# A fused two-layer decoder: ScalarE instead of VectorE copies the attention heads' sums out of bank 6

### What does this kernel compute?

```python
def _L1_attn_ref(x, w_q, w_k, w_v, w_o):
    q = jnp.einsum('bsd,hqd->bhsq', x, w_q)
    k = jnp.einsum('bsd,hqd->bhsq', x, w_k)
    v = jnp.einsum('bsd,hvd->bhsv', x, w_v)
    scores = jnp.einsum('bhsq,bhtq->bhst', q, k)
    causal = jnp.triu(jnp.ones((s, s), dtype=bool), k=1)
    masked = jnp.where(causal, -jnp.inf, scores)
    weights = jax.nn.softmax(masked / jnp.sqrt(jnp.float32(dq)), axis=-1)
    out = jnp.einsum('bhst,bhtv->bhsv', weights, v)
    cat = out.transpose(0, 2, 1, 3).reshape(b, s, -1)
    return jnp.einsum('bsf,df->bsd', cat, w_o)

x = x + _L0_attn_ref(_layernorm(x), ...)
x = x + _L0_xattn_ref(_layernorm(x), ctx, ctx, ...)
x = x + _L0_ffn_ref(_layernorm(x), ...)             # 8 experts, each picks its tokens
x = x + _L1_attn_ref(_layernorm(x), w_q, w_k, w_v, w_o)
x = x + _L1_xattn_ref(_layernorm(x), ctx, ...)      # 16 heads of 8, the top 32 of 77 scores
x = x + _L1_ffn_ref(_layernorm(x), Wr, Wg, Wu, Wd)  # 8 experts, the top 2 of each token
```

### Which lines change?

The function that copies the sum, with its two waits and its signal, moves from VectorE's stream to ScalarE's, and the copy becomes an activation with the function Copy. In ScalarE's stream it stands first in the step after the one in which TensorE made the sum, ahead of the copies of q and k, of v, and of the exponentials of step U+2, also after double steps. The last copy stands ahead of the first copy of the expert weights. TensorE's stream is the same.

```diff
@@ VectorE @@
-            def evac_cat(j):
-                dve.wait_ge(av_ps, j + 1)
-                if j % NP == 0 and j:
-                    dve.wait_ge(wo_ps, j // NP)
-                dve.tensor_copy(catT[:, j % NP, :], ps[:, 6, 0:2 * P]).then_inc(cat_ready, 1)
-
             for U in range(NU):
                 n, r = piece_of(U)
-                for j in range(4 * NP - 1):
-                    if U == FIRST[j + 1] + 1 and not double_step(U - 1):
-                        evac_cat(j)
                 if U + 2 < NU:
                     row_max(U + 2)
...
                 if double_step(U):
-                    for j in range(4 * NP - 1):
-                        if U == FIRST[j + 1]:
-                            evac_cat(j)
                     eight(n, 3)
                     remove(n, 3)
...
-            evac_cat(4 * NP - 1)
@@ ScalarE @@
+            def evac_cat(j):
+                act.wait_ge(av_ps, j + 1)
+                if j % NP == 0 and j:
+                    act.wait_ge(wo_ps, j // NP)
+                act.activation(catT[:, j % NP, :], ps[:, 6, 0:2 * P], ACT.Copy).then_inc(cat_ready, 1)
+
             for U in range(NU):
                 n, r = piece_of(U)
                 spare = ps[:, 7, 0:2 * P]
+                for j in range(4 * NP - 1):
+                    if U == FIRST[j + 1] + 1:
+                        evac_cat(j)
                 for j in range(3, 4 * NP):
                     if U == FIRST[j] - 3:
                         evac_qk(j, 4)
...
             four = ps[:, 4, 0:2 * P]
+            evac_cat(4 * NP - 1)
             for b in range(E):
                 evac_f(b, 0, F_BANKS[b % 2][0])
```

### What did one profiled run look like?

The page is one execution under the profiler, slowest core; times in us unless marked ns, Lnnn a source line. Parts: engine busy times, 40 slices in busy tenths (PEclk is TensorE's granted clock), DMA queues, the critical chain, the costliest instruction groups (busy, mean ns, idle before and its releaser), DMA issues.

```text
span 607.1 us, 12163 instructions
## 1 busy us (share of the span) xinstructions
PE 535.3 (88%) x3982; PEld 421.5 (69%) x3982; DVE 411.4 (68%) x2225; ACT 293.7 (48%) x726; POOL 223.1 (37%) x227
## 2 busy tenths in 40 slices
PE   4888779996999899989999879969889999899997
PEld 2565347874666566768678656668667778899997
DVE  3666865543534598776698998974967798744543
ACT  2334213326765566674763646543774655222221
POOL 5016820003433364563553655550634433340000
PEclk9999799999999999999988989986999999899999
DMA  4600102404000000000000000001520000010000
GB/s 127 188 1 15 53 14 76 150 1 157 3 1 1 0 2 2 2 1 3 1 2 1 2 3 2 1 1 53 192 65 6 18 15 19 18 33 1 27 1 10
DMA packets 23050, 19.17 MB, mean 32 GB/s; under 512 B 2048, under 2 KB 18508, under 8 KB 22989
## 3 DMA queue, kind: packets, MB, share of 16 engines
q1 hardware_dynamic: 22477, 17.36, 9.4%
q0 software_dynamic: 512, 1.05, 0.6%
HBM read 15.38 MB, written 3.01 MB: 30 GB/s over the span
## 4 chain that ended last, share of the span: by engine, by line
PE 56%; DVE 23%; ACT 8%; issue 7%; POOL 4%; DMA 1%; DVEq 0%; POOLq 0%; ACTq 0%
PE ps L1793 48%; DVE wk L1165 5%; PE ps L2183 4%; DVE top L1155 3%; DVE nmax L1101 3%; ACT w_mem L1555 2%; DVE sel_mem L994 1%; ACT prT L1562 1%; PE ps L2245 1%; POOL xs_dram L770 1%; DVE bn L825 1%; DVE xn L838 1%; DVE sel_mem L1289 1%; DVE xn L1128 1%; PE ps L1805 1%
## 5 line engine op out<-in xcount | busy, mean ns | idle before, releaser
L1165 DVE MATCH_REPLACE8 wk<-top,wk 128x77 f32<-128x77 f32 x384 | 80.5, 224 | 0.0
L1101 DVE TENSOR_REDUCE nmax<-ps 128x2 f32<-128x256 f32 (+1 forms) x64 | 51.2, 820 | 37.7 <-PE ps L1793 35.8
L687 POOL TENSOR_TENSOR w_mem<-w_mem,rinv 128x256 f32<-128x256 f32 (+3 forms) x44 | 53.1, 1218 | 51.4 <-DVE rinv L1107 50.8
L1289 DVE TENSOR_TENSOR sel_mem<-gr,ps 128x512 f32<-128x512 f32 x47 | 32.2, 686 | 48.8 <-ACT gr L1736 48.0
L1155 DVE MAX8 top<-wk 128x8 f32<-128x77 f32 x384 | 58.0, 223 | 0.0
L1736 ACT ACTIVATE gr<-ps 128x512 f32<-128x512 f32 x47 | 28.0, 596 | 61.0 <-PE ps L1793 61.0
L1793 PE MATMUL ps<-cat_mem 64*128 64x512 f32 (+7 forms) x272 | 53.1, 470 | 1.5 <-ACT cat_mem L1539 1.5
L1555 ACT ACTIVATE w_mem<-ps,nmax 128x128 f32<-128x128 f32 (+3 forms) x88 | 44.4, 519 | 12.0 <-DVE nmax L1101 11.9
L716 POOL TENSOR_SCALAR wk<-wk 128x616 f32<-128x616 f32 x16 | 28.0, 1753 | 56.6 <-DVEq L1169 56.2
L1793 PE MATMUL ps<-prT,cat_mem 128*64 128x128 f32 x640 | 44.0, 286 | 1.8 <-DVE x L1190 1.3
L611 POOL TENSOR_TENSOR rstd<-var_eps,minus_half 128x4 f32<-128x4 f32 x8 | 8.2, 1025 | 95.0 <-DVE var_eps L831 94.9
(11 more groups left out here) (346 smaller groups left out, 1371.0 us busy)
## 6 DMA issues: line engine op xcount, KB each, us to landing
w_mem<-in_L_ffn_W_dram SPq DMA_DIRECT2D x12, 256.0 KB, 3.1
f_mem<-in_L_ffn_Wg_dram SPq DMA_DIRECT2D x8, 256.0 KB, 2.7
f_mem<-in_L_ffn_Wu_dram SPq DMA_DIRECT2D x8, 256.0 KB, 3.1
f_mem<-in_L_ffn_Wd_dram SPq DMA_DIRECT2D x8, 256.0 KB, 3.9
sel_mem<-in_L_ffn_W_dram SPq DMA_DIRECT2D x4, 256.0 KB, 4.7
xs_dram<-zero SPq DMA_DIRECT2D x1, 960.0 KB, 6.1
ys_dram<-f_mem SPq DMA_DIRECT2D x15, 64.0 KB, 1.5
xs<-xs_dram SPq DMA_DIRECT2D x3, 256.0 KB, 3.4
```

What stands on the lines that cost most here:

```text
L687: pool.tensor_tensor(pr[s][:, :, at:at + n], pr[s][:, :, at:at + n], rinv[:, i % 8, :].unsqueeze(2).to_broadcast([P, 2, n]), ALU.mult)\
L1101: dve.tensor_reduce(nmax[:, i % 8, :], ps[:, 2 * s:2 * s + 2, at:at + (c + 1) * P], X, ALU.max, negate=True).then_inc(nmax_ready, 1)
L1165: dve.match_replace(wk[q][:, t, h, :], top[q][:, t, h, 8 * r:8 * r + 8], src[:, t, h, :], GONE).then_inc(top_step, 1)
L1289: dve.tensor_tensor(hg[s][:, :], gr[s][:, :], ps[:, 2 * s + 1, :], ALU.mult)\
```

### What were the times without the change?

| | |
|---|---|
| time, median of 3 runs | 611.92 us (611.89 to 613.57) |
| profiled execution: its own time, its span | 608.84 us, 607.1 us |
| busy in the span | PE 535.3 us (88%), DVE 411.4 us (68%), ACT 293.7 us (48%), POOL 223.1 us (37%) |
| chain that ended last, by engine | PE 56%, DVE 23%, ACT 8%, issue 7%, POOL 4% |
| the copies L1113 | 32, 406 to 426 ns each, started from 156.8 to 411.3 us |
| waits of PE matmuls for L1113, 156 to 420 us | 2.8 us, 2 times, longest 2.7 us |
| idle time of VectorE ahead of L1113 | 19.0 us, 11 times, ended by PE |

### Faster or slower?

The edit hardly moved the run time (-0.47%).

The changed kernel takes 609.83 us (median of 22 runs, 604.81 to 611.5) against 610.94 us for the kernel before in the runs beside them. The two medians lie 1.1 us apart, the means (608.66 and 611.07 us) 2.4 us. The ratio on record is 0.9953, with a 95% interval of 0.993 to 0.9976: faster by 0.47%, or 2.9 us of 610.94 us. The profiled execution took 610.07 us, its span 608.3 us. That one is no shorter than the 607.1 us of before; the next rows say why.

What follows compares the result with a forecast made beforehand. The prediction took TensorE to bound the first three quarters of the attention and VectorE to be full from about 338 to 400 us; -4 - 1 - 0.5 + 2 = -3.5 us gave 608.4 us, range 604.0 to 611.6 us.

Steps and rivals of the forecast that it cites:

- About 4 us where VectorE is full, eleven copies: From about 338 to 400 us, eleven copies each hold the chain for 0.33 to 0.34 us or more: about 4 us gained.
- TensorE's wait of 2.7 us for a copy gives 1 us: At 360.25 us, behind 2.43 us of normalising, ScalarE would make the copy earlier: 1 us gained.
- Two or three copies between 206 and 245 us give 0.5 us: Between 206 and 245 us, where the chain also passes through the top-32 rounds, two or three copies gain 0.5 us.
- ScalarE pays 2 us at five places: Between 170 and 290 us, an added 0.38 us copy ahead of chained exponentials shows in full at perhaps five places: 2 us lost.

### Why was the prediction right, and where its steps were not?

The forecast was 608.4 us from 611.92 us, a ratio of 0.994; measured were 609.83 us and a ratio of 0.9953 (0.993 to 0.9976). The side and the size were right. That the size came out so near is in part luck. The sum had 4 us, 1 us and 0.5 us of gain and 2 us of cost; the runs show 1.0 us, nothing beyond it, 0.33 us and no cost, and 1.0 us of gain that the sum did not have. So 4.2 us of gain too much stood against 3.0 us too little.

**The main cause.** The gain comes from five of the 32 copies, those that VectorE made where VectorE set the pace: at 304, 345, 360, 370 and 403 us of the kernel before. Each of the first four held everything behind it by the 0.33 us between its start and the start of VectorE's next instruction, the last by 1.0 us, and together they give 2.3 us, or 0.38%, within the measured interval of 0.24% to 0.70%. With these five copies alone on ScalarE the kernel took 607.9 us against 612.13 us, a ratio of 0.9935 (0.9896 to 0.9973), and its trace runs at one distance, within 0.2 us, from that of the whole change to the end; with the other 27 alone it was 0.998 (0.9944 to 1.0016), with none of the five steps. VectorE was freed of 13.7 us of work; the other 11 us or so of it shortened nothing and became idle time of VectorE.

**"About 4 us where VectorE is full, eleven copies."** The prediction let eleven copies between 338 and 400 us hold the chain by 0.33 us each. The mechanism was right and the count wrong. From item 24 on (an item is a pair of heads on 256 tokens) each item takes two steps, so only five copies stand between 338 and 400 us (345, 360, 370, 381 and 393 us), and the last two were not on the chain, since VectorE waited for TensorE right behind them, by 0.08 and 0.94 us. The term is 3 x 0.33 = 1.0 us. The wait behind the copy at 393 us, in the kernel before:

```profile
394.19 1.23 DVE L1101 TENSOR_REDUCE nmax<-ps 128x2 f32<-128x1024 f32 x1 [0.94 <-PE ps L1793]
```

**"TensorE's wait of 2.7 us for a copy gives 1 us."** This was the copy at 360 us, behind a long normalising. Moving it gives what VectorE is freed of, 0.33 us, which is counted above, and nothing for the wait. With that copy alone on ScalarE, TensorE got rid of the wait and waited 2.08 us at the next transposes instead, and the stretch on VectorE from that normalising to the second row maximum behind it went from 6.75 to 6.43 us. The kernel took 612.61 us against 612.39 us, a ratio of 1.0013 (0.9971 to 1.0054).

**"Two or three copies between 206 and 245 us give 0.5 us."** They give nothing: TensorE's stream in the changed kernel keeps 4.88 to 4.91 us of distance to that of the kernel before from 97 to 281 us. A row in the chain did not suffice: the copy at 218 us stood in it, with the next row maximum right behind, at 218.24 us. In the changed kernel that maximum gained 0.06 us in place of 0.33 us and then had to wait for TensorE, which was hardly quicker than VectorE there. The kernel before (its chain), then the changed one:

```profile
218.00 0.33 DVE sel_mem L1113
```

```profile
223.06 1.22 DVE L1101 TENSOR_REDUCE nmax<-ps 128x2 f32<-128x1024 f32 x1 [0.18 <-PE ps L1789]
```

One copy gave its 0.33 us at 304 us instead, outside the stretch that was named.

**"ScalarE pays 2 us at five places."** The added copies were to delay exponentials that were on the chain between 170 and 290 us. It pays nothing. Its copy took 380 ns, as estimated, but it stands where ScalarE waited for TensorE before its next copy; that wait fell from 43.5 to 33.8 us. With every copy made twice, 9.4 us more of ScalarE, the distance of TensorE's stream to that of the changed kernel stayed within 0.03 us from 159 to 283 us. That ScalarE's rows are on the chain does not mean that it has no slack at the place where work is added: there they began when the row maxima came.

**What the sum left out.** The copy at 403 us, the most valuable of all. It waited 0.57 us for TensorE in the middle of VectorE's double step, and the normalising that TensorE waited for stood behind it; moved to ScalarE, TensorE's wait fell from 1.77 to 0.78 us. It was 1.77 us in all four kernels whose VectorE made this copy, and 0.78 or 0.79 us in all four whose ScalarE did.

**What the Trainium skill says of it.** "Perfetto Trace Analysis", section "Optimizing Scalar/DVE Operations", says that moving some work from VectorE to ScalarE may make sense where VectorE is saturated. The trace agrees, and narrows it: where VectorE was busy for 40.5 of 54 us, moving gained nothing, and where it was busy for 51.6 of 55 us, three of five moved copies counted.

**What stays open.** After 409 us the trace of before had TensorE at half clock, 1.2 GHz, for 10.2 us, and that of after at full clock, 2.4 GHz; between the kernel before and the one with the copy at 403 us alone moved this makes 4.5 us. If it always went with the change, the gain would be 2.3 + 4.5 = 6.8 us, or 1.1%, which the interval excludes. The low clock came in all four traces with the long wait for the normalising, and in one of the four with the short one.

The times of all runs, with the mean clock of each, say more than single traces. Over the eight kernels the time falls by about 0.49 us for each 0.001 of mean granted clock (one straight line, fitted to 47 runs of the kernel before, taken beside the experiments, and to 84 of the others). By that fit, at equal mean clock, the changed kernel is 1.8 us faster than the one before (1.1 to 2.5 us), the one with the five copies alone moved 2.8 us (1.9 to 3.6), the one with the other 27 0.3 us (-0.6 to 1.2). So the 2.3 us of the five copies are there without the clock's help. Whether the change also makes the low clock rarer stays open: the mean over the runs was 0.968 in the changed kernel and 0.966 in the one before, and these runs were not taken side by side.

### What carries over to other kernels?

Count what a moved instruction is worth place by place: it gives its own spacing only where the engine that loses it runs without a gap to the next wait of the chain, and nothing where that engine waits soon after, or would wait once it is quicker by that much. A row of the chain shows the first of these, not the last. An in-order copy that itself waits, in the middle of a long run of work, costs its wait as well, and is the first to move. A receiving engine that waits for the same producer right behind the place takes the work for nothing; and a long wait that is removed lasts only as far as the next one on another engine's account.

### What did the runs show of the hardware that was not expected?

Executions of one kernel differ by more than the change gives, and the time goes with the mean granted clock. The 22 runs of the changed kernel go from 604.81 to 611.5 us: the seven with a mean granted clock of 0.972 or more took 604.81 to 607.32 us, and the twelve with 0.966 or less 609.81 to 611.5 us.

The same fall to half clock, 3.4 us long, cost time at one place and none at another. In the trace of before, the fall from 361.1 to 364.5 us held VectorE up, as the wait for TensorE ahead of its row maximum shows:

```profile
365.89 0.96 DVE L1101 TENSOR_REDUCE nmax<-ps 128x2 f32<-128x768 f32 x1 [1.33 <-PE ps L1793]
```

In the trace with the copy at 360 us alone moved, a fall from 351.0 us on, where VectorE was full, left VectorE's stream at one distance (1.74 to 1.76 us) to the kernel before, which had no fall there, from 342 to 360 us.

Falls came where TensorE was busy nearly all the time, too: from 290 to 345 us of the kernel before it was busy for 51.41 of 55 us, at a granted clock of 0.94, and ahead of the fall at 309.9 us its last idle time was the 0.18 us before 304.63 us.
